# A gated cross-attention block on eight cores: the second attention's context is turned and its key weights are split inside the first attention

## The edit

The raw context stays in a tile of its own (the normalised one takes the place of `unit_k`). PE turns it near the end of the first attention (`rT`), where ACT and DVE write its high and low parts. The second attention's key weights load in the first stage into the last slot of the experts' staging buffer and are split there, on ACT (`whigh`) and GpSimd; the fourth expert's load moves to the routing stage, behind that split. The second context loads ahead of the latent weights, the row constants load in two parts, and the front of the three orders is new; ACT's high parts of the first expert's weights (`split`) move from the front of the stage towards its end. Routing loses these loads, the turns and the split, and its preparation has 14 events where it had 18.

```diff
...
+W1 = H1 * PAD + D
...
 XA0_PE = [
-    ("cT", 0, 0), ("cT", 0, 1), ("xT", 0, 0), ("kv", 0, 0), ("cT", 1, 0), ("cT", 1, 1), ("lat", 0, 0), ("kv", 0, 1),
-    ("kv", 0, 2), ("xT", 1, 0), ("kv", 1, 0), ("lat", 1, 0), ("lat", 0, 1), ("kT", 0, 0), ("kT", 0, 1), ("qT", 0, 0),
-    ("sc", 0, 0), ("sc", 0, 1), ("kv", 1, 1), ("pt", 0, 0), ("sc", 0, 2), ("kv", 1, 2), ("pv", 0, 0), ("pt", 0, 1),
+    ("cT", 0, 0), ("cT", 0, 1), ("xT", 0, 0), ("kv", 0, 0), ("kv", 0, 1), ("cT", 1, 0), ("cT", 1, 1), ("lat", 0, 0),
+    ("kv", 0, 2), ("kv", 1, 0), ("xT", 1, 0), ("kv", 1, 1), ("kT", 0, 0), ("kT", 0, 1), ("qT", 0, 0), ("lat", 1, 0),
+    ("lat", 0, 1), ("sc", 0, 0), ("sc", 0, 1), ("kv", 1, 2), ("pt", 0, 0), ("sc", 0, 2), ("pv", 0, 0), ("pt", 0, 1),
     ("sc", 0, 3), ("lat", 1, 1), ("pv", 0, 1), ("pt", 0, 2), ("pv", 0, 2), ("kT", 1, 0), ("kT", 1, 1), ("qT", 1, 0),
     ("pt", 0, 3), ("sc", 1, 0), ("sc", 1, 1), ("pv", 0, 3), ("pt", 1, 0), ("sc", 1, 2), ("wo", 0, 0), ("pv", 1, 0),
-    ("pt", 1, 1), ("sc", 1, 3), ("pv", 1, 1), ("pt", 1, 2), ("pv", 1, 2), ("pt", 1, 3), ("pv", 1, 3), ("wo", 1, 0),
+    ("pt", 1, 1), ("sc", 1, 3), ("rT", 0, 0), ("pv", 1, 1), ("pt", 1, 2), ("rT", 0, 1), ("pv", 1, 2), ("pt", 1, 3),
+    ("rT", 1, 0), ("pv", 1, 3), ("rT", 1, 1), ("wo", 1, 0),
 ]
 XA0_ACT = [
-    ("cT", 0, 0), ("cT", 0, 1), ("xT", 0, 0), ("split", 0, 0), ("kv", 0, 0), ("cT", 1, 0), ("cT", 1, 1), ("lat", 0, 0),
-    ("split", 0, 1), ("rrl", 0, 0), ("kv", 0, 1), ("kv", 0, 2), ("hil", 0, 0), ("xT", 1, 0), ("rrc", 0, 0), ("kv", 1, 0),
-    ("hic", 0, 0), ("hic", 0, 1), ("lat", 1, 0), ("kT", 0, 0), ("qT", 0, 0), ("lat", 0, 1), ("rrl", 1, 0), ("sc", 0, 0),
-    ("kv", 1, 1), ("sc", 0, 1), ("kv", 1, 2), ("pt", 0, 0), ("sc", 0, 2), ("hil", 1, 0), ("lat", 1, 1), ("rrc", 1, 0),
-    ("sc", 0, 3), ("pt", 0, 2), ("hic", 1, 0), ("hic", 1, 1), ("kT", 1, 0), ("qT", 1, 0), ("sc", 1, 0), ("sc", 1, 1),
-    ("pt", 1, 0), ("hT", 0, 0), ("sc", 1, 2), ("sc", 1, 3), ("pt", 1, 2), ("hT", 1, 0),
+    ("cT", 0, 0), ("cT", 0, 1), ("xT", 0, 0), ("kv", 0, 0), ("kv", 0, 1), ("cT", 1, 0), ("cT", 1, 1), ("lat", 0, 0),
+    ("kv", 0, 2), ("rrl", 0, 0), ("rrc", 0, 0), ("kv", 1, 0), ("hil", 0, 0), ("hic", 0, 0), ("hic", 0, 1), ("xT", 1, 0),
+    ("kv", 1, 1), ("kT", 0, 0), ("qT", 0, 0), ("lat", 1, 0), ("lat", 0, 1), ("sc", 0, 0), ("kv", 1, 2), ("sc", 0, 1),
+    ("rrl", 1, 0), ("pt", 0, 0), ("sc", 0, 2), ("hil", 1, 0), ("rrc", 1, 0), ("lat", 1, 1), ("sc", 0, 3), ("whigh", 0, 0),
+    ("pt", 0, 2), ("hic", 1, 0), ("hic", 1, 1), ("kT", 1, 0), ("qT", 1, 0), ("sc", 1, 0), ("sc", 1, 1), ("pt", 1, 0),
+    ("hT", 0, 0), ("sc", 1, 2), ("split", 0, 0), ("split", 0, 1), ("sc", 1, 3), ("rT", 0, 0), ("pt", 1, 2), ("rT", 0, 1),
+    ("rT", 1, 0), ("hT", 1, 0), ("rT", 1, 1),
 ]
 XA0_DVE = [
-    ("moments", 0, 0), ("x", 0, 0), ("cn", 0, 0), ("x", 0, 1), ("identh", 0, 0), ("xn", 0, 0), ("xn", 1, 0), ("moments", 1, 0),
-    ("cn", 1, 0), ("ssc", 0, 0), ("ssl", 0, 0), ("once", 0, 0), ("ssc", 0, 1), ("unl", 0, 0), ("ssc", 0, 2), ("lol", 0, 0),
-    ("unc", 0, 0), ("unc", 0, 1), ("loc", 0, 0), ("loc", 0, 1), ("kT", 0, 1), ("ssc", 1, 0), ("ssl", 1, 0), ("sc", 0, 0),
-    ("sc", 0, 1), ("unl", 1, 0), ("diag", 0, 0), ("ssc", 1, 1), ("sc", 0, 2), ("diag", 0, 1), ("ssc", 1, 2), ("pt", 0, 1),
-    ("lol", 1, 0), ("sc", 0, 3), ("diag", 0, 2), ("unc", 1, 0), ("unc", 1, 1), ("loc", 1, 0), ("loc", 1, 1), ("diag", 0, 3),
-    ("kT", 1, 1), ("pt", 0, 3), ("sc", 1, 0), ("sc", 1, 1), ("diag", 1, 0), ("sc", 1, 2), ("diag", 1, 1), ("wo", 0, 0),
-    ("pt", 1, 1), ("sc", 1, 3), ("diag", 1, 2), ("diag", 1, 3), ("pt", 1, 3), ("wo", 1, 0),
+    ("x", 0, 0), ("moments", 0, 0), ("x", 0, 1), ("cn", 0, 0), ("xn", 0, 0), ("xn", 1, 0), ("identh", 0, 0),
+    ("moments", 1, 0), ("cn", 1, 0), ("ssc", 0, 0), ("ssc", 0, 1), ("ssl", 0, 0), ("ssc", 0, 2), ("once", 0, 0),
+    ("unl", 0, 0), ("unc", 0, 0), ("unc", 0, 1), ("lol", 0, 0), ("loc", 0, 0), ("loc", 0, 1), ("once", 0, 1), ("kT", 0, 1),
+    ("ssc", 1, 0), ("ssc", 1, 1), ("sc", 0, 0), ("sc", 0, 1), ("ssl", 1, 0), ("diag", 0, 0), ("unl", 1, 0), ("ssc", 1, 2),
+    ("sc", 0, 2), ("diag", 0, 1), ("pt", 0, 1), ("lol", 1, 0), ("sc", 0, 3), ("diag", 0, 2), ("unc", 1, 0), ("unc", 1, 1),
+    ("loc", 1, 0), ("loc", 1, 1), ("diag", 0, 3), ("kT", 1, 1), ("pt", 0, 3), ("sc", 1, 0), ("sc", 1, 1), ("diag", 1, 0),
+    ("sc", 1, 2), ("diag", 1, 1), ("wo", 0, 0), ("pt", 1, 1), ("sc", 1, 3), ("diag", 1, 2), ("rT", 0, 0), ("diag", 1, 3),
+    ("rT", 0, 1), ("pt", 1, 3), ("rT", 1, 0), ("wo", 1, 0), ("rT", 1, 1),
 ]
...
+    core.ctx = core.w0_stack.enter_context(nc.sbuf_tensor("ctx", [CP, B, CT, CD], F32))
+    core.cT1 = core.w0_stack.enter_context(nc.sbuf_tensor("xa1_cT", [CF, B, 2, 2, C], F16))
+
+    core.w1kv = core.w_staged[0:CF, STAGES - 1, 0:2 * W1].rearrange("p (c n) -> p c n", c=2)
+    core.w1_hi, core.w1_lo = (core.w_first[0:CF, RING - 1, z, 0:2 * W1].rearrange("p (c n) -> p c n", c=2) for z in range(2))
     with Stage(core, "xa0") as st:
-        ctx = st.sb("ctx", [CP, B, CT, CD])
+        ctx = core.ctx
...
-        cn = ctx
...
+        cn = unit_k[:, :, :, 0:CD]
...
-        add = ctx[0:S, 0, :, :].rearrange("p t d -> p (t d)")[:, 0:D]
...
                 context(0)
                 sp.dma_start(core.ident[:], inp["ident"]).then_inc(ident_in, 16)
                 sp.dma_start(wkv[:], inp["w0kv"].rearrange("(c p) n -> p c n", p=CF)).then_inc(wkv_in, 16)
+                context(1)
                 sp.dma_start(wl[:], inp["w0l"].rearrange("(c p) n -> p c n", p=128)).then_inc(wl_in, 16)
-                context(1)
-                load_first(core, sp, 0)
+                sp.dma_start(core.rows[:, GAINS], inp["rows"][:, GAINS].broadcast_to([128, GAINS.stop - GAINS.start]))\
+                  .then_inc(gains_in, 16)
                 sp.dma_start(masks[:].rearrange("p b c -> p (b c)"), inp["mask"].broadcast_to([S, B * C]))\
                   .then_inc(mask_in, 16)
-                sp.dma_start(core.rows[:, 4:NROWS], inp["rows"][:, 4:NROWS].broadcast_to([128, NROWS - 4])).then_inc(rows_in, 16)
+                sp.dma_start(core.w1kv, inp["w1kv"].rearrange("(c p) n -> p c n", p=CF)).then_inc(core.w1_in, 16)
+                load_first(core, sp, 0)
+                sp.dma_start(core.rows[:, OTHERS], inp["rows"][:, OTHERS].broadcast_to([128, NROWS - OTHERS.start]))\
+                  .then_inc(rows_in, 16)
                 sp.dma_start(wo[:], inp["w0o"].rearrange("(c p) n -> p c n", p=128)).then_inc(wo_in, 16)
                 sp.wait_ge(zeroed, 1)
                 for b in range(B):
 
                     sp.dma_start(core.gate_query[:, :, b, b * E0:(b + 1) * E0],
                                  inp["gate_query"].rearrange("(c p) n -> p c n", p=128)).then_inc(gate_query_in, 16)
-                for e in range(1, STAGES):
+                for e in range(1, STAGES - 1):
                     load_first(core, sp, e)
                 for e in range(RING):
                     load_second(core, sp, e)
...
+                power(xrstd[:], xve[:], S, B)
+                pool.wait_ge(var_ready, 2)
                 power(crstd[:, 0, :], cve[:, 0, :], CP, CT)
-                pool.wait_ge(var_ready, 2)
-                power(xrstd[:], xve[:], S, B)
                 pool.wait_ge(var_ready, 3)
                 power(xve2[:], xve2[:], S, B)
                 pool.wait_ge(var_ready, 4)
                 power(crstd[:, 1, :], cve[:, 1, :], CP, CT)
+                pool.wait_ge(core.w1_hi_ready, 1)
+                pool.tensor_tensor(core.w1_lo, core.w1kv, core.w1_hi, ALU.subtract).then_inc(core.w1_lo_ready, 1)
                 for j in EARLY:
                     split_low(core, pool, j)
...
+                    if what == "rT":
+                        dve.wait_ge(core.rT_hi, at("rT", b, j))
+                        dve.tensor_tensor(core.cT1[:, b, j, 1, :], bank_of("rT", b, j)[0:CF, 0:C], core.cT1[:, b, j, 0, :],
+                                          ALU.subtract).then_inc(core.rT_lo, 1)
                     if what == "wo":
 
+                        if b == 0:
+                            dve.wait_ge(gate_ready, 1)
+                            dve.wait_ge(rows_in, 16)
+                            dve.tensor_scalar(bo[:], core.row("bo0"), core.gate[0:S, 0:1], None, ALU.mult).then_inc(const, 1)
+                            dve.wait_ge(const, 4)
...
+                    if what == "whigh":
+                        act.wait_ge(core.w1_in, 16)
+                        act.activation(core.w1_hi, core.w1kv, ACT.Copy).then_inc(core.w1_hi_ready, 1)
+                    if what == "rT":
+                        act.wait_ge(core.rT_written, at("rT", b, j))
+                        act.activation(core.cT1[:, b, j, 0, :], bank_of("rT", b, j)[0:CF, 0:C], ACT.Copy)\
+                           .then_inc(core.rT_hi, 1)
...
+                    if what == "rT":
+                        for t in range(CT):
```

(103 more changed lines are left out.)

## What the kernel has to compute

```python
# block 1: attention over layernormed context, then 16 routed experts
xn, ln = layernorm(context), layernorm(x)
q, (k, v) = ln @ Wq.T, concat([xn @ Wkv.T, ln @ Wlkv.T])
x = x + tanh(g_xattn[0]) * (softmax(rmsnorm(q) * SCALE @ rmsnorm(k).T + mask) @ v @ Wo.T + bo)
affinity = sinkhorn(x_norm @ gate_query.T / exp(log_temp), n_iters=6)
gates, idx = top_k(affinity, 64)            # then the 16 experts on the picked tokens
# block 2: attention over the raw context, then self-attention and 8 experts
k, v = context @ Wk + bk, context @ Wv + bv
```

## Baseline

| | |
|---|---|
| time, three runs | 441.09, 445.07, 450.61 us (median 445.07) |
| the profiled execution | 441.86 us, span 440.1 us on its slowest core (cores: 436.6 to 440.1) |
| busy share of the span | PE 74%, DVE 62%, ACT 47%, GpSimd 38% |
| attention: 0 to 75.5 us | PE turns the first heads' keys (L651) at 35.70 us |
| routing: 75.5 to 121 us | DVE scales the logits at 81.28 us, the first iteration begins at 81.63 us |
| granted clock of PE | 1.00 from 36 to 76 us, 0.58 from 76 to 82, 0.50 from 82 to 90, 0.80 from 90 to 113 |
| L738, GpSimd's low part of half an expert's weights | 2175 ns each, x32 |
| L870 and L874, last DVE drains of keys and values | 0.59 and 0.73 us, ahead of the copy of the places at 120.55 us |

### Profiler output for the unedited kernel

One profiled execution on the slowest core, in us unless ns is written; L12 is line 12 of the kernel. 1 busy time (PEld: TensorE's weight loads), 2 busy tenths in 40 slices (PEclk: granted clock), 3 DMA queues, 4 the chain that ended last, 5 costly groups with the idle time before them and its releaser, 6 DMA issues. The chain is left out here.

```text
span 440.1 us, 7743 instructions; the slowest of 8 cores (436.6 to 440.1 us)
## 1 busy us (share of the span) xinstructions
PE 326.8 (74%) x2818; PEld 256.9 (58%) x2818; DVE 272.4 (62%) x570; ACT 208.0 (47%) x492; POOL 168.0 (38%) x114
## 2 busy tenths in 40 slices
PE   1588885286179999999996177975177755699996
PEld 0234564254179889888894145754035533599996
DVE  3477553668874535445432878963854773989863
ACT  2446442254347566575650136761346732464731
POOL 2220000325175756657520945541723140355510
PEclk9889999559569999999999559995588975989999
DMA  6996100760013899999500852100034003044000
GB/s 181 275 303 225 61 1 0 199 247 1 0 52 132 308 328 291 319 293 319 167 2 0 227 160 91 56 1 1 5 138 144 2 2 142 1 144 145 1 1 22
DMA packets 36005, 54.89 MB, mean 125 GB/s; under 512 B 2548, under 2 KB 26624, under 8 KB 35840
## 3 DMA queue, kind: packets, MB, share of 16 engines
q1 hardware_dynamic: 35440, 54.16, 38.8%
q10 hardware_dynamic: 528, 0.24, 0.2%
HBM read 54.17 MB, written 0.23 MB: 124 GB/s over the span
## 5 line engine op out<-in xcount | busy, mean ns | idle before, releaser
L738 POOL TENSOR_TENSOR w_first<-w_staged,w_first 128x1024 f16<-128x1024 f32 x32 | 69.0, 2175 | 51.8 <-ACT w_first L729 50.8
L1628 POOL TENSOR_TENSOR m_split<-m_staged,m_split 128x1024 f16<-128x1024 f32 x24 | 50.9, 2126 | 52.8 <-ACT m_split L1621 52.8
L1237 PE MATMUL ex_yb<-w_second,ex_h 128*128 128x256 f32 x256 | 59.2, 384 | 0.2 <-DVE ex_yf L1128 0.2
L1237 PEld LDWEIGHTS ex_yb<-w_second,ex_h 128*128 128x128 f32 x256 | 47.4, 190 | 6.3 <-issue 0.5
L1225 PE MATMUL ex_hid<-ex_xT,w_first 128*128 128x128 f16 x768 | 47.7, 224 | 1.7 <-ACT ex_xT L1169 1.6
L1225 PEld LDWEIGHTS ex_hid<-ex_xT,w_first 128*128 128x128 f16 x768 | 45.1, 100 | 4.5 <-issue 4.3
L1182 ACT ACTIVATE ex_h<-ex_hid,b 128x128 f32<-128x128 f32 x128 | 36.6, 369 | 19.8 <-PE ex_hid L1225 19.8
L1133 DVE SCALAR_TENSOR_TENSOR ex_y<-ex_yf,ex_slot_gate,ex_y 128x256 f16<-128x256 f32 x16 | 32.3, 2021 | 9.3 <-ACT ex_y L1196 9.3
L1128 DVE TENSOR_TENSOR ex_yf<-ex_yb,b 128x256 f32<-128x256 f32 x16 | 6.8, 425 | 49.7 <-PE ex_yb L1237 49.7
L2158 PE MATMUL ex_z<-hT,m_split 128*128 128x224 f16 x192 | 25.1, 270 | 4.4 <-DVE ex_p L2084 4.4
L1621 ACT ACTIVATE m_split<-m_staged 128x1024 f16<-128x1024 f32 x24 | 24.8, 1047 | 5.4 <-PEq L102 3.6
(11 more groups left out here) (351 smaller groups left out, 729.4 us busy)
## 6 DMA issues: line engine op xcount, KB each, us to landing
w_staged<-in_w SPq DMA_DIRECT2D x16, 1024.0 KB, 10.3
w_second<-in_w SPq DMA_DIRECT2D x16, 1024.0 KB, 7.9
m_staged<-in_m_w SPq DMA_DIRECT2D x24, 512.0 KB, 5.5
b<-in_b SPq DMA_DIRECT2D x1, 2048.0 KB, 10.9
xa_wl<-in_w0l SPq DMA_DIRECT2D x1, 768.0 KB, 10.7
rows<-in_rows SPq DMA_DIRECT2D x1, 608.5 KB, 15.6
route_wkv<-in_w1kv SPq DMA_DIRECT2D x1, 576.0 KB, 5.7
xa_ctx<-in_ctx SPq DMA_DIRECT2D x2, 281.2 KB
```

The source lines that it names most:

```text
L738: eng.tensor_tensor(core.w_first[:, e % RING, 1, at], core.w_staged[:, e % STAGES, at], core.w_first[:, e % RING, 0, at], ALU.subtract).th ...
L1237: last = pe.matmul(yb[0:SLOTS, 0:D], h[:, e % 2, f, :], core.w_second[:, e % RING, f * D:(f + 1) * D], start=(f == 0), stop=(f == FC - 1))
L1628: eng.tensor_tensor(core.m_split[e][:, 1, n, :], core.m_staged[:, e % M_STAGED, n, :], core.m_split[e][:, 0, n, :], ALU.subtract).then_inc ...
```

## On the chip

Faster: a run takes 1.1% less time than it did.

The changed kernel takes 438.49 us (median of 4 runs, 437.20 to 439.35) where the kernel before takes 445.14 us (median of 4). The ratio is taken from fast runs alone, so it is not that of the two medians: 0.9889, 95% interval 0.9842 to 0.9936. That is 1.1% faster, about 4.9 us, a little over half of the 9 us that were forecast. The profiled execution took 439.00 us, with spans of 431.5 to 437.2 us by core.

The account below looks back on a forecast made before the run. Attention and routing were taken as dependency chains through PE, ACT and DVE, with no engine full. From 443 us undisturbed, attention's 3.5 us and routing's 5.5 us (9 us) gave 434 us, range 428 to 441.

Parts of the forecast that it names:

- The front of the attention: Start of the attention stage: without ACT's and DVE's waits, first key turns at about 28 us instead of 35.7, 7.5 us saved.
- What the attention gives back: Denser part of the attention: three GpSimd splits cost DVE 1.5 to 2 us each, plus a drain; stage keeps 3.5 us.
- one closing drain: End of the attention stage: one more DVE drain closes it, costing 0.5 us.
- the low clock: Start of routing: PE's key products begin at the lower clock, perhaps holding back first pauses; 3 us lost in the slow case.
- Routing, forecast 5.5 us: Routing stage: the first iteration's wait, turns in the pauses and drains together save 5.5 us.
- The first iteration with what leads to it: First of routing's six iterations: its wait for the key weights' subtraction and context moves away, 8.3 to 4.5 us, saving 3.8.
- the five others together: Routing's other five iterations, 4.5 us each: four turns leave the pauses, worth about 1 us in all.
- selection to places: Late routing: the drains between selection and placing go away, saving 0.7 us.
- the two stages' saving reaches the end: Behind attention and routing nothing is changed, so what these two stages save should reach the kernel's end.

## Review

### Why the prediction of 434 us was too low

**The outcome.** The median went from 445.14 to 438.49 us; by the ratio of the runs (0.9889, interval 0.9842 to 0.9936) the kernel is 1.1% faster, about 4.9 us where 9 were forecast. The gain is the routing stage's, 5.3 us; the attention stage, which was to bring 3.5 us, ended 1.2 us later. The main cause is GpSimd's three subtractions of weights, moved into its tight part: they held DVE, and PE's clock fell behind that. With them alone left out, the stage ended 6.6 us earlier and the kernel took 431.83 us.

**The front of the attention, forecast 7.5 us earlier: right.** The first key turns come at 27.56 us instead of 35.24 us, 7.7 us earlier, as the mean of the eight cores. ACT no longer stands 5.8 us for the first expert's weights, and the second context comes 3.7 us earlier.

**What the attention gives back: this step failed.** The prediction charged each of three GpSimd subtractions 1.5 to 2 us of DVE time and one closing drain 0.5 us, which is 5 to 6.5 us, and then left the stage 3.5 us; by its own terms it should have left 1 to 2.5 us. The true give-back was 8.9 us. GpSimd's subtractions account for 6.6 us, of which two stretched DVE operations are 4 us (3.18 instead of 1.02 us, and 2.07 instead of 0.28 us; beside the remaining subtraction no DVE operation was stretched). So the price of one hold was about right. The remainder, 2.6 us, is a term that the sum didn't have: while DVE is held, PE stands, and its granted clock falls to 0.5. On five of eight cores it stayed there from about 50 to 62 us, where before the change every core was at 1.00 until 70 us. Filling PE's waits with useless products kept the clock at 1.00 and ended the stage 3.5 us earlier with all of GpSimd's work in place, 2.9 us of it behind the second sequence's key turns, where no fall is seen without GpSimd's work. In the run that left out only the first expert's subtractions, the two cores whose clock fell for long needed 4.6 to 5 us more than the six others, which had a short fall, for the same work. Which cores fall for long was not the same in two traces, and why is not shown. The prediction named the low clock only for routing.

Two DVE operations ended only with or behind GpSimd's, a subtraction with two SBUF inputs and a product of an SBUF tile with a column (a tensor_scalar), while one that reads PSUM and one SBUF tile kept its 0.67 us beside GpSimd. The Trainium skill, SBUF — State Buffer, section "Who interferes with whom", says that a DVE instruction with two SBUF inputs contends with a GpSimd instruction that reads SBUF, that one with at most one SBUF input outside the 2-port modes does not, that a tensor_scalar can enter these modes, and that in them the one that issues first gets the shared pair for its whole instruction. The trace agrees, as GpSimd began first both times (46.09 against 46.89 us, and 62.86 against 62.99 us); that the tensor_scalar was in such a mode is not shown. PE's clock stayed at 1.00 once its waits were filled. The Trainium skill, TensorE: Matmul & The Clock Gate, section "What's actually happening", says that the lower level is the default and that activity releases it; the run with filled waits agrees. The changed kernel's core 5 does not: by the profile PE was busy for all of the 12 us from 50 to 62 us and stayed at 0.50.

**Terms that were not priced.** With ACT's high parts, moved into the same part of the stage, left out as well, it ended 1.2 us earlier (at 68.76 instead of 69.96 us); 0.4 us of that is seen on cores whose clock held, and most of the rest is that fewer cores had a short fall. Of the 8.9 us there remain 1.1 us, for the turns of the raw context, the last drain and the new order of the middle; these were not tried apart. About half of it lies behind the second key turns, from where the stage takes 21.8 us without any splits and 21.2 us before the change, which fits the 0.5 us that the prediction had for a closing drain. Even without GpSimd's work PE's clock fell briefly on five cores ahead of the second key turns, worth 1.2 to 2.7 us on those cores; the cause of these falls stays open.

**Routing, forecast 5.5 us: right in its sum and nearly so in its parts.** It takes 5.3 us less. The first iteration with what leads to it is 3.5 us shorter (forecast 3.8), the five others together 1.1 us (forecast 1), selection to places 0.7 us (forecast 0.7). The low clock at the start of routing held up the first pauses little: DVE waits 0.8 us for ACT there on every core, where it had waited 1.2 to 2.7 us. This part is read from the two traces on all eight cores; no run undid it. In every run of the changed kernel and its variants, routing up to the end of its first iteration took 9.4 us, whatever the attention before it did.

**That the two stages' saving reaches the end: right.** From the places on, the kernel takes 319.4 us before and 319.8 us after, and the run that ended the attention 6.6 us earlier ended its cores' spans 6.9 us earlier.

### What to carry to other kernels

Work moved off a path is placed by what it holds, not only by which engine looks idle: GpSimd was free for 31 us, but two of its three subtractions stopped DVE in the one chain that PE waited for. Where a stage is an alternation of engines, count for every new wait of PE also its products at the lower clock behind it, in this kernel 1.2 us for a short fall and 5.8 to 6.2 us for a long one, against 2.2 us of hold; look at the granted clock by core and by stretch, since three of eight cores behaved otherwise here, and a difference of two means can be a difference in how many cores fell. And add up the terms once more before writing the sum.

### What the runs showed of the hardware

- One wait of PE of 2.2 us could be followed by 12 us at the lower level, although PE was busy for all of those 12 us by the profile (core 5 after the change). On other cores of the same run, with the same DVE hold (3 and 7), the clock came back within 4 us.
- With all eight cores at work before the change, the clock was granted at 1.00 from 34 to 70 us on every core, with PE busy for 8.9 to 9.9 us from 38 to 50 us and for 10.2 to 10.6 us from 50 to 62 us.
- Products without a use held the clock (1.00 from 34 to 70 us on eight cores), but cost 3.1 us of stage time where little had to be held (only two cores had a short fall before 66 us): 71.89 us with them, 68.76 us without.
